# CIN kernel: the eighteen leftover products of layer 0 made once for four groups, on GpSimd instead of VectorE

## What was changed

The leftover product, its two copies and its subtraction are done once for a quarter (512 columns) and no longer once for a pair (256 columns). In the steady state the product and the subtraction are issued by GpSimd, between its additions: the product for the next quarter in the second group of a quarter, the subtraction in the third; the copies stay on ScalarE, after the last scaling of the same group as the product. VectorE no longer has any of it but the first quarter's. `z_rest` holds four groups, and the matmul takes the pair's columns of it. The first quarter's layout is filled in another order, since the leftover rows are wanted for all of it at the start; the code of these fills (`first_parts`, `first_copy`, and the counts that TensorE waits for) is left out below.

```diff
@@ -46,6 +46,8 @@
 RUNS += [[(0, REST_LEFT, REST, 2)], [(0, REST_RIGHT, REST, 2)]]
 WRAP = REST_RIGHT + 2 * REST - 1
 HI, HI_AGAIN, LO = 0, 32, 64
+FIRST_FILLS = [[(0, 0), (1, 0)], [(2, 0), (3, 0)], [(4, 0), (4, 1)], [(5, 0), (5, 1)], [(6, 0), (6, 1)],
+               [(0, 1), (1, 1)], [(2, 1), (3, 1)]]
 REST_ROWS = LO + REST
 QG = 4
 QUARTERS = GPT // QG
@@ -159,8 +161,8 @@
 
         x_lay = sb("x_lay", [P, 2, LAYS, QC])
         z = sb("z", [P, 2, KT, PAIR * P])
-        rest_z = sb("rest_z", [REST, PAIR * P])
-        z_rest = sb("z_rest", [REST_ROWS, PAIR * P], F32R)
+        rest_z = sb("rest_z", [REST, QC])
+        z_rest = sb("z_rest", [REST_ROWS, QC], F32R)
         x1_hi = sb("x1_hi", [P, 4 * P], F32R)
         x1_lo = sb("x1_lo", [P, 4 * P], F32R)
 
...
@@ -322,7 +322,7 @@
 
 
                 wait(sp, s_z, t, GPT, QG * (q - 1))
-                wait(sp, s_rest_z, t, PPT, QG // PAIR * (q - 1))
+                wait(sp, s_rest_z, t, QUARTERS, q - 1)
                 if q == 0:
 
                     wait(sp, s_xf, t, XF, XF)
@@ -414,6 +414,19 @@
                 wait(pool, s_pool, t, GPT * POOL_STEPS, n)
                 nc.gpsimd.tensor_tensor(out_, a, b, ALU.add).then_inc(s_pool, 1)
 
+            def rest_products(t, q):
+
+                wait(pool, s_lay[q % 2], t, 16 * LAYOUTS * QUARTERS // 2, 16 * LAYOUTS * (q // 2 + q % 2))
+                wait(pool, s_zlo, t, QUARTERS, q)
+                nc.gpsimd.tensor_tensor(rest_z[:, :], x_lay[0:REST, q % 2, NA + NB, :],
+                                        x_lay[0:REST, q % 2, NA + NB + 1, :], ALU.mult).then_inc(s_rest_z, 1)
+
+            def z_low(t, q):
+
+                wait(pool, s_zhi, t, QUARTERS, q + 1)
+                nc.gpsimd.tensor_tensor(z_rest[LO:LO + REST, :], rest_z[:, :],
+                                        z_rest[HI:HI + REST, :].bitcast(F32), ALU.subtract).then_inc(s_zlo, 1)
+
             def body(t, first, last):
                 now, ahead = (NOW_FIRST, NEXT_FIRST) if first else (NOW, NEXT)
                 done, begun = F - sum(now), 0
@@ -436,6 +449,13 @@
                             n = ahead[i] * m // POOL_STEPS - ahead[i] * (m - 1) // POOL_STEPS
                             gather(emb, ids_tile, range(begun, begun + n), s_gather)
                             begun += n
+                        if m == 2 and i % QG == 1 and not (last and i + QG >= GPT):
+                            rest_products(t, i // QG + 1)
+                        if m == 1 and i % QG == 2 and not (last and i + QG >= GPT):
+
+                            wait(pool, s_pool, t, GPT * POOL_STEPS, POOL_STEPS * i + m)
+                            z_low(t, i // QG + 1)
+                            wait(pool, s_zlo, t, QUARTERS, i // QG + 2)
 
             pool.wait_ge(s_ids_first, 16)
             gather(emb_first, ids_first, range(F), s_gather_first, s_issued)
@@ -459,10 +479,10 @@
                 c = pair % 2 * PAIR * P
                 nc.scalar.activation(x1_hi[:, c:c + PAIR * P], cin0, ACT.Identity, bias=b0_sb[:, 0:1]).then_inc(s_x1hi, 1)
 
-            def z_high(t, pair):
-
-                wait(act, s_rest_z, t, PPT, pair + 1)
-                wait(act, s_cin0, t, PPT, pair)
+            def z_high(t, q):
+
+                wait(act, s_rest_z, t, QUARTERS, q + 1)
+                wait(act, s_cin0, t, PPT, QG // PAIR * q)
                 nc.scalar.copy(z_rest[HI:HI + REST, :], rest_z[:, :])
                 nc.scalar.copy(z_rest[HI_AGAIN:HI_AGAIN + REST, :], rest_z[:, :]).then_inc(s_zhi, 1)
 
...
@@ -559,8 +579,8 @@
                         scale(t, i, m)
                         if m == 2 and i % PAIR == PAIR - 1 and not (last and i + 1 >= GPT):
                             x1_high(t, (i + 1) // PAIR)
-                        if m == 2 and i % PAIR == 0 and not (last and i + PAIR >= GPT):
-                            z_high(t, i // PAIR + 1)
+                        if m == 4 and i % QG == 1 and not (last and i + QG >= GPT):
+                            z_high(t, i // QG + 1)
                         if m == 2 and i == 2 and not first:
                             res1_copy(t - 1)
                             res2_copy(t - 1)
@@ -589,13 +609,12 @@
                 x_f_copy(a)
             act.wait_ge(s_const, 16 * 6)
             for i in range(0, ZLEAD, PAIR):
-                for m in (0, 2) if i == 0 else (4, 6):
+                for m in (0, 2, 4) if i == 0 else (5, 6):
                     act.wait_ge(s_spread, m + 1)
                     first_copy(nc.scalar.copy, m, s_first_act)
-                if i == 0:
+                if i == PAIR:
                     act.wait_ge(s_zero, 1)
                     z_high(0, 0)
-                if i == PAIR:
                     x1_high(0, 0)
             act.wait_ge(s_top, 16 * 6)
             act.wait_ge(s_bias, 2)
@@ -641,19 +660,16 @@
                                         lay[:, NA:NA + NB, :].unsqueeze(1).broadcast_to([P, NA, NB, P]),
                                         ALU.mult).then_inc(s_z, 1)
 
-            def rest_products(t, pair):
-
-                i = PAIR * pair
-                q = i // QG
+            def rest_products(t, q):
+
                 wait(dve, s_lay[q % 2], t, 16 * LAYOUTS * QUARTERS // 2, 16 * LAYOUTS * (q // 2 + q % 2))
-                wait(dve, s_zlo, t, PPT, pair - 1)
-                both = slice(i % QG * P, (i % QG + PAIR) * P)
-                nc.vector.tensor_tensor(rest_z[:, :], x_lay[0:REST, q % 2, NA + NB, both],
-                                        x_lay[0:REST, q % 2, NA + NB + 1, both], ALU.mult).then_inc(s_rest_z, 1)
-
-            def z_low(t, pair):
-
-                wait(dve, s_zhi, t, PPT, pair + 1)
+                wait(dve, s_zlo, t, QUARTERS, q)
+                nc.vector.tensor_tensor(rest_z[:, :], x_lay[0:REST, q % 2, NA + NB, :],
+                                        x_lay[0:REST, q % 2, NA + NB + 1, :], ALU.mult).then_inc(s_rest_z, 1)
+
+            def z_low(t, q):
+
+                wait(dve, s_zhi, t, QUARTERS, q + 1)
                 nc.vector.tensor_tensor(z_rest[LO:LO + REST, :], rest_z[:, :],
                                         z_rest[HI:HI + REST, :].bitcast(F32), ALU.subtract).then_inc(s_zlo, 1)
 
@@ -708,15 +724,11 @@
                         multiply_add(*before, 0)
                     if not (last and i + ZLEAD >= GPT):
                         products(t, i + ZLEAD)
-                    if i % PAIR == 0 and not (last and i + PAIR >= GPT):
-                        rest_products(t, i // PAIR + 1)
                     if before:
                         multiply_add(*before, 1)
                         multiply_add(*before, 2)
                     if i % PAIR == PAIR - 1 and not (last and i + 1 >= GPT):
                         x1_low(t, (i + 1) // PAIR)
-                    if i % PAIR == 0 and not (last and i + PAIR >= GPT):
-                        z_low(t, i // PAIR + 1)
                     if i % PAIR == PAIR - 1 and not (last and i + 1 >= GPT):
                         res0_sum(t, (i + 1) // PAIR)
                     if before:
@@ -752,24 +764,24 @@
                 nc.vector.tensor_tensor(w1_lo[:, cols], w1_raw[:, cols], w1_hi[:, cols].bitcast(F32),
                                         ALU.subtract).then_inc(s_w1lo, 1)
             wrap()
-            for i in range(0, ZLEAD, PAIR):
-                for m in (1, 3) if i == 0 else (5,):
-                    dve.wait_ge(s_spread, m + 1)
-                    first_copy(nc.vector.tensor_copy, m, s_first_dve)
-
-                dve.wait_ge(s_first_act, 2 if i == 0 else 4)
-                dve.wait_ge(s_first_dve, 2 if i == 0 else 3)
-                if i == 0:
-                    rest_products(0, 0)
-                products(0, i)
-                products(0, i + 1)
-                if i == 0:
-                    z_low(0, 0)
-                    for half in range(2):
-                        x_bd_first(half)
-                else:
-                    x1_low(0, 0)
-                    res0_sum(0, 0)
+            for m in (1, 3):
+                dve.wait_ge(s_spread, m + 1)
+                first_copy(nc.vector.tensor_copy, m, s_first_dve)
+            dve.wait_ge(s_first_act, 2)
+            dve.wait_ge(s_first_dve, 1)
+            products(0, 0)
+            products(0, 1)
+            dve.wait_ge(s_first_act, 3)
+            dve.wait_ge(s_first_dve, 2)
+            rest_products(0, 0)
+            for half in range(2):
+                x_bd_first(half)
+            z_low(0, 0)
+            dve.wait_ge(s_first_act, 5)
+            products(0, 2)
+            products(0, 3)
+            x1_low(0, 0)
+            res0_sum(0, 0)
             dve.wait_ge(s_bias, 2)
             tiles(dve, body)
             for m in range(DC):
@@ -818,8 +830,9 @@
                 if k < KT:
                     nc.tensor.matmul(cin0, w0[:, k, :], z[:, pair % 2, k, :], start=(k == 0), stop=False)
                 else:
-                    wait(pe, s_zlo, t, PPT, pair + 1)
```

(18 more changed lines are left out.)

## The program it belongs to

```python
e = jnp.stack([tbl_0[ids[:, 0]], ..., tbl_38[ids[:, 38]]], axis=1)      # 1024 x 39 x 16
X0 = Xi = e
for W, b in [(W0, b0), (W1, b1), (W2, b2)]:                             # 128 outputs each
    Wr = W.reshape(128, 39, Xi.shape[1])
    Xi = jnp.einsum('hjk,bjd,bkd->bhd', Wr, X0, Xi) + b[None, :, None]
    res.append(Xi.sum(axis=2))
h = jnp.concatenate([jnp.concatenate(res, axis=1), dense_ctx], axis=1)  # 1024 x 400
h = jnp.maximum(h @ W_top1 + b_top1, 0.0)
h = jnp.maximum(h @ W_top2 + b_top2, 0.0)
y = h @ W_top3
```

## The kernel as it stood

| | |
|---|---|
| median of 3 runs | 1395.46 us (1394.75 to 1395.92) |
| profiled execution | 1397.94 us, its span 1396.0 us |
| TensorE busy | 1305.9 us (94%) |
| VectorE busy | 1195.7 us (86%) |
| GpSimd busy | 1033.3 us (74%) |
| ScalarE busy | 887.3 us (64%) |
| granted TensorE clock, mean | 0.994 |
| ScalarE's `z_rest` copies waited for VectorE's `rest_z` | 168.9 us, 56 waits |
| ScalarE's scaling waited for TensorE | 231.9 us, 230 waits |
| VectorE's multiply-adds waited for TensorE | 104.7 us, 100 waits |
| TensorE waited for the first gather | 43.8 us, one wait |
| later passes of a product for ScalarE (mean of one) | 395 ns |

### Its profile

The page is one execution under the profiler, slowest core; times in us unless marked ns, Lnnn a source line. Parts: engine busy times, 40 slices in busy tenths (PEclk is TensorE's granted clock), DMA queues, the critical chain, the costliest instruction groups (busy, mean ns, idle before and its releaser), DMA issues.

```text
span 1396.0 us, 23063 instructions
## 1 busy us (share of the span) xinstructions
PE 1305.9 (94%) x6196; PEld 1045.0 (75%) x6196; DVE 1195.7 (86%) x2981; ACT 887.3 (64%) x2984; POOL 1033.3 (74%) x850
## 2 busy tenths in 40 slices
PE   0689998999999999999999999999999999999998
PEld 0567776887778777887778877788778877788777
DVE  2269999699996999789997899969998799978994
ACT  1156766576675767566665667757675676756773
POOL 7778788678885788777886788867887678844652
PEclk9899999999999999999999999999999999999999
DMA  6121221122110311112111221113111121111000
GB/s 227 29 65 44 43 53 31 38 53 60 44 38 17 64 45 45 45 26 57 38 40 45 52 57 35 40 22 67 47 45 44 23 57 38 45 43 41 6 1 1
DMA packets 100718, 63.18 MB, mean 45 GB/s; under 512 B 71852, under 2 KB 78264, under 8 KB 99933
## 3 DMA queue, kind: packets, MB, share of 16 engines
q1 hardware_dynamic: 89900, 58.95, 16.0%
q0 software_dynamic: 10688, 2.76, 2.6%
HBM read 13.92 MB, written 2.24 MB: 12 GB/s over the span
## 4 chain that ended last, share of the span: by engine, by line
PE 45%; DVE 28%; POOL 11%; issue 8%; ACT 7%; DMA 0%; DVEq 0%; POOLq 0%; ACTq 0%
PE y_act L828 15%; PE y_dve L828 13%; DVE parts L693 12%; DVE z L639 7%; POOL parts L415 6%; PE cin L819 5%; PE misc L862 5%; ACT scaled L486 5%; DVE rest_z L651 5%; POOL emb_first L402 3%; PE g_ps L852 3%; POOL emb L402 2%; DVE x L701 2%; PE misc L873 1%; ACT g_sb L475 1%
## 5 line engine op out<-in xcount | busy, mean ns | idle before, releaser
L486 ACT ACTIVATE scaled<-y_act,x_bd 128x128 f32<-128x128 f32 x2560 | 721.5, 384 | 253.0 <-PE y_act L828 231.9
L693 DVE SCALAR_TENSOR_TENSOR parts<-y_dve,x_bd,parts 128x128 f32<-128x128 f32 x2432 | 667.0, 340 | 118.2 <-PE y_dve L828 104.7
L415 POOL TENSOR_TENSOR parts<-parts,scaled 128x512 f32<-128x512 f32 x384 | 543.6, 1416 | 204.7 <-ACT scaled L486 185.8
L828 PE MATMUL y_act<-w_hi,x_hi 128*128 128x512 f32 x640 | 327.3, 511 | 20.0 <-ACT scaled L486 11.1
L402 POOL DMA_INDIRECT emb<-in_tbl,ids_tile x295 | 286.4, 971 | 50.7 <-POOL parts L415 22.6
L828 PE MATMUL y_dve<-w_hi,x_hi 128*128 128x512 f32 (+1 forms) x640 | 269.2, 421 | 17.1 <-DVE parts L693 17.1
L828 PE MATMUL y_act<-w_hi,x_lo 128*128 128x512 f32 x640 | 253.1, 395 | 0.0
L828 PE MATMUL y_act<-w_lo,x_hi 128*128 128x512 f32 x640 | 253.0, 395 | 0.0
L828 PE MATMUL y_dve<-w_hi,x_lo 128*128 128x512 f32 (+1 forms) x640 | 244.1, 381 | 0.0
L828 PE MATMUL y_dve<-w_lo,x_hi 128*128 128x512 f32 (+1 forms) x640 | 243.8, 381 | 0.0
L819 PE MATMUL cin<-z,w 128*128 128x256 f32 x768 | 229.4, 382 | 0.0
(11 more groups left out here) (101 smaller groups left out, 939.5 us busy)
## 6 DMA issues: line engine op xcount, KB each, us to landing
x_lay<-x_f SPq DMA_DIRECT2D x465, 78.0 KB
emb<-in_tbl,ids_tile POOLq DMA_INDIRECT x295
x_diag<-x_bd SPq DMA_DIRECT2D x256, 9.8 KB
x_lay<-x_f SPq DMA_DIRECT2D x155, 22.0 KB
g_sb<-in_w_t SPq DMA_DIRECT2D x1, 2496.0 KB, 16.6
w<-in_w_t SPq DMA_DIRECT2D x1, 2496.0 KB, 22.3
x_lay<-x_f SPq DMA_DIRECT2D x62, 36.0 KB
turned<-emb SPq DMA_DIRECT2D x7, 312.0 KB, 5.2
```

The lines of the kernel that those rows point to most:

```text
L415: nc.gpsimd.tensor_tensor(out_, a, b, ALU.add).then_inc(s_pool, 1)
L486: ins = nc.scalar.activation(to[:, k * H:(k + 1) * H], y_act[(AC * i + m) % ACT_BANKS][:, k * H:(k + 1) * H], ACT.Copy, scale=x_bd[:, i, j ...
L693: nc.vector.scalar_tensor_tensor(out=acc, in0=bank[:, k * H:(k + 1) * H], scalar=x_bd[:, i, j:j + 1], in1=acc, op0=ALU.mult, op1=ALU.add). ...
L828: ins = nc.tensor.matmul(bank[:, 0:hi - lo], x[:, i % 4 * P:(i % 4 + 1) * P], w[:, lo:hi], start=(p == 0), stop=(p == 2))
```

## On the chip

The edit saved 1.1% of the run time.

| | before | after |
|---|---|---|
| median, us | 1395.11 | 1379.88 |
| lowest to highest of 4 | 1393.57 to 1395.92 | 1378.0 to 1381.72 |
| ratio, 95% interval | | 0.9892 (0.9875 to 0.9909) |
| span of the profiled execution, us | 1396.0 | 1378.8 |
| GpSimd busy, us | 1033.3 | 1105.1 |

15.2 us are saved, where 38 were forecast. The time lies inside the range, but the gain is less than half of what was expected.

The account below looks back on a forecast made before the run. TensorE was taken as the limit: 74 us of hidden waiting and its open idle time, less the first gather's wait, gave at most about 100 us; a bit over a third, 38 us, gave 1358 us, range 1335 to 1383.

Parts of the forecast that it names:

- ScalarE's waits of 168.9 us for the leftover product: ScalarE stands still until VectorE's small product is there; these 168.9 us of waits should vanish nearly whole.
- the chain spends 2.28 us: In the steady-state chain between two `rest_z` products, 2.28 us run from the product's start to the first copy's end.
- the change takes 123 us from VectorE: On VectorE, 64 products of mostly 1499 ns and 64 subtractions of mostly 417 ns go: 1.92 us a pair.
- TensorE's longer first passes hide 74 us of waiting: TensorE's first pass for ScalarE takes 511 ns against 395 later; 116 ns times 640 is waiting recorded as busy.
- at most about 100 us are to be had: Ceiling on TensorE: 74 us of hidden waiting, and about 90 us open idle, some 44 of it the first gather.
- all four engines have near 17 us of work in a pair: In a pair, all four engines have near 17 us of work, so they will still stop each other.
- a bit over a third of the 100 us: The share of TensorE's about 100 us taken as the gain, 38 us, since the four engines still stop each other.
- GpSimd gets 90 us: GpSimd gets two operations of about 1.4 us, 32 times; from 1033 us busy it reaches some 1120, still under TensorE.
- the strongest way to a slower kernel: GpSimd falls behind where gathers meet new operations; all 90 us on the path against 74 gained gives 1411 us; slower 0.08.
- the gain is 38 us: For the whole kernel, 38 us saved, giving 1358 us; faster by over 0.2% had chance 0.89.

## Afterwards

### Why the prediction was right in direction and wrong in size

The main cause, outright: the change gained by ending ScalarE's wait for VectorE's leftover product, and paid for it with 94 us of new instructions on GpSimd, which had no room for them in about half of each tile. The forecast was 1358 us, 38 us less than before; measured were 1379.88 against 1395.11, 15 us less. In the kernel before, with only ScalarE's two copies (and the subtraction behind them) made later in the group and all work left for each pair on VectorE, the kernel took 1365.05 us against 1394.05, 29 us less. The change ends the same wait and gets 14 us less out of it: that is what the quarter's work, as the change places it, costs more than the pairs' work on VectorE.

Where that price is paid shows in the times between the starts of the copies of `g_sb`, 16 in a tile, in the fifth tile (us; a group's copy is made two groups later, and all five kernels issue their gathers):

| kernel | first to eighth copy | to the sixteenth | to the next tile's first |
|---|---|---|---|
| before | 71.25 | 75.96 | 17.05 |
| after | 69.36 | 74.99 | 16.43 |
| as after, product and subtraction made by VectorE | 69.38 | 73.42 | 18.18 |
| before, with copies and subtraction later | 69.29 | 73.10 | 16.95 |
| as after, product and subtraction left out | 69.34 | 71.59 | 16.43 |

After the change, the kernel is behind the one without the leftover work in the second column alone, by 3.4 us in such a tile. In that part GpSimd is busy for 69.75 of 74.99 us, and 4.9 of the other 5.2 are gaps of 0.2 us or less between its instructions: it is full. The seven stretches from tile to tile differ by 30 us, 9 of them in the first.

Point by point:

- That ScalarE's waits of 168.9 us for the leftover product would vanish nearly whole: right, 19.0 us are left. But the wait is no cost by itself: with most gathers left out the kernel before took 1365.46 us, 29 less, while ScalarE still waited 143.2 us for the product. So the wait and the gathers cost their 29 us together, and taking away either gives them back; by which path they act on each other wasn't followed.
- That the chain spends 2.28 us from the product's start to the end of the first copy: misread, it is to the end of the second. Nothing hangs on it.
- That the change takes 123 us from VectorE: somewhat small, the 128 operations took 133 us there. VectorE's busy time fell by 106, since its products `z` went from 200 to 221 us.
- That TensorE's longer first passes hide 74 us of waiting, so that at most about 100 us are to be had: wrong in size. With the product and the subtraction left out altogether the kernel took 1348.24 us, so the ceiling was 46 us. TensorE's first pass still averaged 509 ns there against 394 for a later one, with TensorE at 82% of the chain, so this difference isn't waiting that a faster neighbour gives back.
- That all four engines have near 17 us of work in a pair, so that a bit over a third of the 100 us is seen: a guess, and its premise is off. In the second part of the fifth tile ScalarE had 13.3 us in a pair and TensorE 18.3. That the forecast gain stayed under the real ceiling of 46 us is luck: the third came from no row.
- That GpSimd gets 90 us, reaches 1120 us busy and stays under TensorE, so that it needs no term in the sum: this is the step that failed. The amount was right: 31 products of mostly 1297 ns and 31 subtractions, 24 of about 1.9 us and 7 of 1.26, are 94 us, and the busy time came to 1105.1 us, since the additions got shorter. Its price of nothing was wrong: the runs show 32 us. A busy share of the whole span doesn't show the stretches where GpSimd is full. In the second part of a middle tile it was already busy for 85% of the time and went to 93%. In the chain that ended last its share went from 11% to 28%, and VectorE's multiply-adds waited 60.6 us for its sums, where they had waited 10.9. Leaving out most gathers brought the kernel after to 1351.52 us, 3 us from the kernel without the leftover work. A second product on GpSimd, 40 us of instructions, cost 31 us, up to 17 of them by a lower TensorE clock behind the waits.
- That the strongest way to a slower kernel is GpSimd falling behind: the mechanism was right and acted in part, but it stood beside the sum and not in it. The kernel after pays 32 us over the one without the leftover work, a third of a microsecond for each of the 94 that GpSimd got.
- That the gain is 38 us: the sum that the runs give is 46 us that the leftover work cost before, less 32 that it costs after, about 15 us.

What the engine change as such was worth: nothing in sum. With the product and the subtraction made for four groups but by VectorE, the kernel took 1378.29 us, within the intervals of the change (ratios 0.9882 and 0.9892). The table shows two amounts that cancel. With the work off GpSimd the second part of the tile is 1.6 us shorter, and the third is 1.8 us longer: there the product for the second quarter of the next tile, 1.78 us long, stands in VectorE's order ahead of multiply-adds and of the low part of layer 1's input, `x_lo`, and TensorE waits for these. The chain that ended last has it so (start us, length us, what):

```profile
888.77 1.70 DVE rest_z L660
...
892.54 0.40 DVE x_lo L685
892.94 0.04 issue
892.99 0.97 PE y_act L838 x3
```

In the whole span TensorE's first passes waited 15.2 us for `x_lo` in that kernel. With the work for each pair on VectorE and the copies later they waited 4.7.

Part of the moved time was never work. A VectorE instruction with both inputs in SBUF and a GpSimd instruction wait for each other. The timelines of the kernel before, GpSimd and then VectorE (start us, length us):

```profile
710.51 1.30 POOL L415 TENSOR_TENSOR parts<-scaled 128x512 f32<-128x512 f32 x1
711.95 1.83 POOL L415 TENSOR_TENSOR parts<-parts,scaled 128x512 f32<-128x512 f32 x1
```

```profile
710.60 2.04 DVE L639 TENSOR_TENSOR z<-x_lay 128x768 f32<-128x768 f32 x1
712.56 1.50 DVE L651 TENSOR_TENSOR rest_z<-x_lay 18x256 f32<-18x256 f32 x1
```

`z` takes 0.94 us when no GpSimd addition runs (at 65.40 us) and 2.04 here: by its length it gets going when the first addition ends at 711.81. The second addition takes 1.83 and not 1.30, as if it got going when `z` ends, and `rest_z`, 0.41 us alone, takes 1.50, as if it got going when the second addition ends; each of these fits within 0.2 us. In the kernel before, 55 of 64 `rest_z` products started while a GpSimd addition ran and took 1.48 us in the mean, the other 9 took 0.41. So about 59 us of what left VectorE (55 times 1.07 us) was time in which it stood in this queue. On GpSimd the work stands in the same queue: its subtraction took 1.26 us alone and 1.9 beside `z`. The Trainium skill, in "SBUF — State Buffer", section "Who interferes with whom", says that a VectorE instruction with two SBUF inputs contends with a GpSimd instruction that reads SBUF, and that the lock on the ports they share is exclusive; the trace agrees, with 0.41 against 1.48 us.

Open: why the same work costs some 13 us less when it is done for each pair on VectorE (1365.05 us) than for each quarter (1378.29) is known in part. By the `g_sb` copies 8 us lie in the seven stretches from tile to tile, and all of it in their third parts, where the quarter's product stands ahead of `x_lo`. Another 5 us lie before the first group (98.4 against 103.3 us). The order in which the first quarter is filled doesn't explain them alone: the kernel before fills it as the one with 98.4 us does, and its first copy comes at 102.5.

### What to carry to other kernels

When an engine that handles its instructions in order stands still for a product that it only passes on, try first to make that instruction later in its queue: here a different place for two copies and a subtraction gave 29 us, and moving and batching the work, with the copies as late, 15. Before work is moved to an engine that is idle "26% of the time", read its busy time in the stretches where its own peaks lie (here the gathers), and give each added microsecond a price in the sum. Ask too what the moved instruction will stand in front of in its new place. And don't take all of an instruction's busy time as work that another engine can relieve: 1.07 of the leftover product's 1.48 us was a wait for GpSimd, and moving it to GpSimd doesn't end such waits.

### What the runs showed of the hardware

- 18 rows cost GpSimd what 128 rows cost: 1297 ns for 18x512, 1289 in the mean for an addition of 128x512. VectorE made the same 18x512 product in 672 ns with no addition beside it, a ratio of 1.93. The Trainium skill, in "GPSIMD Engine Reference", section "3. Performance versus the Vector engine", gives 1.96 for an addition of two tensors of 2,048 fp32 columns; the trace agrees.
- GpSimd's subtraction into float32r took 1.90 us where VectorE's `z` was still running (24 times) and 1.26 where it wasn't (7), so the wait goes both ways. Such a case after the change, GpSimd and then VectorE:

```profile
100.58 1.90 POOL L427 TENSOR_TENSOR z_rest<-rest_z,z_rest 18x512 fp32r<-18x512 f32 x1
```

```profile
99.22 2.12 DVE L658 TENSOR_TENSOR z<-x_lay 128x768 f32<-128x768 f32 x1
```

  `z` ends at 101.34, 0.76 us into the subtraction, near the 0.64 us that the subtraction is longer.
- A gap of 2.46 us without a matmul was followed by 3.4 us at a mean grant of 0.59 (of 2.4 GHz, so for the most part at the level of 1.2), in the kernel that makes the product twice; by these two numbers that cost about 1.4 us of TensorE's time on top of the gap (an estimate, 3.4 times 0.41).
